# Biases added by VectorE instead of by thin matmuls, and half of the last weighted sum moved to TensorE

## The chip, the cores and the metric

The kernel runs on one core of one Trainium2 chip. The metric is device microseconds (us) of one execution, from the first instruction to the last. PE is TensorE, DVE is VectorE, ACT is ScalarE, POOL is GpSimd, SP is SyncE, which here only waits and issues transfers. A name such as PEq or SPq in a row is the engine's instruction queue.

## The reference

Four stages follow one another on 6250 tokens of 256 features, each of the form `x = x + stage(layernorm(x))`:

```python
# L0_gnn: edge features summed by source node, then a small MLP
agg = segment_sum(edge_attr, src) / maximum(counts, 1)
y = relu([x, agg, u] @ W1 + b1) @ W2 + b2
# L0_ffn: 8 experts of three layers each, weighted per token
w = softmax(x @ Wr + br)
h = relu(bn(x @ W1[e] + b1)); h = relu(bn(h @ W2[e] + b2))
y = sum_e w[:, e] * (h @ Wo[e] + bo[e])
# L1_gnn: messages of 100000 edges, batch norm, tanh
# L1_ffn: graph attention gives scores; the top 2 of 4 experts weigh
out = sum_e g[:, e] * (gelu(x @ W1[e] + b1[e]) @ W2[e] + b2[e])
```

## The kernel before

Each engine has its own program; semaphores order them. Tokens are taken in 13 groups of four tiles of 128 (`GROUPS`, `TG`). `X` holds all tokens in SBUF.

**The dense part** (L0_gnn's MLP and L0_ffn) is a software pipeline: `dense_turns` runs a "front" part of group 0, a loop of 12 turns ("both": the front of group i+1 woven into the experts of group i), and a "back" part. The weave is the hand-written list `order`, which PE, DVE and ACT all follow step by step. `first`, `second`, `third` are the three layers of an expert, `mlp1` and `mlp2` the two layers of the MLP, `turn1` and `turn2` transposes, `logits` the router, `gates` the transposes of the router's weights, `bias` the sum of the expert biases, `hand` the copy that hands the turned tokens to the experts. PE writes outputs in PSUM banks 6 and 7 in turn (`into_outputs`); DVE adds them to `X` (`added`):

```python
if kind == "mlp2":
    into_outputs(lambda j: [(ones[0:1, :], gb2r)] + [(HG[:, m, cols(j)], gw2[:, m, :]) for m in range(KG)])
if kind == "gates":
    for j in range(TG):
        mm = pe.transpose(bank[3][0:NX, cols(j)], gate_next[:, j, :], ident[:])
if kind == "bias":
    into_outputs(lambda j: [(gateT[:, cols(j)], bo)])
```

So `b2` of the MLP comes in as a matmul whose stationary operand has one row, and all eight `bo` as one of eight rows. At the end of a turn DVE norms the finished group into `xl3`, ACT stores it to DRAM (`s_xst` counts the stores), and DVE norms the next group (`s_xln`), works out the edge means (`s_at`), and goes on. Meanwhile POOL scatters edge records to DRAM with one indirect transfer an instruction (L814); this has nothing to do with the dense part, but POOL's next loop, which gathers the normed tokens for the messages of L1_gnn (L838), waits for `s_xst` of all groups, for the first records in `mring` (SP, L702, issued when SP's staging loop is through) and for the scatters ahead of it in its own program.

**The message parts** are a convolution (POOL gathers 832 times at L838; DVE makes one-hots and adds; PE multiplies), the last scatters, and the attention messages (POOL gathers 1072 times at L850 from `gat`), into which the matmuls of the last expert layer are woven. Their outputs, not yet weighted because the gates depend on all messages, are stored to DRAM (`experts_out`, 2 MB a group).

**The tail.** When the last messages are summed, DVE works out scores and gates (L1519 to L1589) and then `combine`, for each of 13 groups, adds four experts times four tiles, each by one `scalar_tensor_tensor` (L1600). The outputs come back through a ring of three slots (`YR`, `yring`, 2 MB each), fetched by SP (`fetch`, L746), which also stores `X` (`store`, L749) after `s_comb`:

```python
for e in range(NE):
    for j in range(TG):
        d.add(v.scalar_tensor_tensor(out=x_, in0=yring[slot][:, e, j, :], scalar=gate_, in1=x_, op0=ALU.mult, op1=ALU.add))
```

PE, ACT and POOL have nothing to do in the tail. SP issues the first three fetches after its last load of message records, while POOL still gathers.

Of the kernel before, what the change touches and what calls it, by code (L numbers as in the profile page):

```python
# [23 lines left out]
ALU = mybir.AluOpType  # L24
# [55 lines left out]
def build(nc, t, out):  # L80
# [61 lines left out]
    HP, YP = KG + NX * 2 * KD, 4 + 2 * NX  # L142

    ctx = ExitStack()
    with ctx:
# [74 lines left out]
        YR = 3  # L220
        yring = [rB.take(NE, TG, D) for _ in range(YR)]
# [9 lines left out]
        bo = rB.take(D, rows=NX)  # L231
        gb2r = rB.take(D, rows=1)
# [10 lines left out]
        rest1 = rS.ap[:, rS.at:rS.at + 2 * SC * EA].rearrange("p (c w) -> p c w", w=EA)  # L243
        xTb, xl3 = rS.take(KD, W), rS.take(TG, D)
# [21 lines left out]
        rows1 = rH.take(2 * SC, D)  # L266

# [34 lines left out]

        rA = Region("rA", 2 * W)
        lo0 = rA.take(g0.cols)
        rA.restart()
        attrT, gateT = rA.take(W, rows=EA), rA.take(W, rows=NX)
# [78 lines left out]
        def upper(a, w):  # L385
# [11 lines left out]
                   (gw1, by_k(gW1[0:D, :])), (gw1e, gW1[D:D + EA, :]), (gw2, by_k(t["L0_gnn_W2"])), (gb2r, row(t["L0_gnn_b2"])),  # L397
                   (brr, row(t["L0_ffn_br"])), (wr, by_k(t["L0_ffn_Wr"])), (bo, t["L0_ffn_bo"]), (wg[:], by_k(t["L1_ffn_W_gat"]))]
# [56 lines left out]
        s_pass = sem("pool_passed")  # L455
        s_vpass = sem("dve_passed")
        s_ppass = sem("pe_passed")
        s_spass = sem("sp_passed")
# [26 lines left out]
        s_gtp = sem("gates_turned")  # L485
        s_gT = sem("gates_in_sbuf")
# [43 lines left out]
        s_yin = [sem(f"outputs4_back{n}") for n in range(3)]  # L530
# [7 lines left out]
        free_again = [s_nhr, s_nb, s_nt, s_hr, s_yr, s_fhr, s_fyr] + s_yst  # L538
# [9 lines left out]
        def no_edge(a, g):  # L548
# [14 lines left out]
                 ("turn2", 0), ("first", 5), ("third", 4), ("logits", 0), ("second", 5), ("first", 6), ("third", 5), ("gates", 0),  # L563
                 ("second", 6), ("first", 7), ("third", 6), ("bias", 0), ("hand", 0), ("second", 7), ("first", 0), ("third", 7)]
        assert [e for k, e in order if k == "third"] == list(range(NX))
        HIDDEN = {"first": KD, "second": KD, "mlp1": KG}
        OUTS = {"third": 2, "mlp2": 2, "bias": 2}
        FRONT_H, FRONT_Y = KG + KD, 4
# [55 lines left out]
        def _(sp):  # L624
# [17 lines left out]
            for n, g in enumerate(graphs):  # L642
# [27 lines left out]
                def stage_pairs(first, last):  # L670

                    with sp.Fori(0, last - first) as i:
                        for s in range(2):

                            sp.wait_ge(s_sc[s], i * (16 * k) + (scattered + first * 16 * k))
                            sp.sem_inc(s_spass, 1)
                            stage(n, i * (2 * k) + (2 * first + s) * k, s)
# [30 lines left out]
            with sp.Fori(0, C1 - 1) as i:  # L708
                for s in range(2):
                    sp.wait_ge(s_g1[s], i * (16 * SC) + 16 * SC)  # L710
                    sp.sem_inc(s_spass, 1)
                    sp.wait_ge(s_oh1[s], i * SC + SC)
                    sp.sem_inc(s_spass, 1)
# [22 lines left out]
            with sp.Fori(0, C2 - 1) as i:  # L736
                for s in range(2):
                    sp.wait_ge(s_g2[s], i * (16 * SC) + 16 * SC)
                    sp.sem_inc(s_spass, 1)
                    sp.wait_ge(s_oh2[s], i * SC + SC)  # L740
                    sp.sem_inc(s_spass, 1)
# [1412 lines left out]
```

## Time and profile before

| what | value |
|---|---|
| median of 3 runs | 5562.64 us (5559.17 to 5563.71) |
| the profiled execution | 5563.95 us, span 5562.2 us |
| busy | PE 3959.8 us (71%), DVE 3095.8 (56%), ACT 1680.3 (30%), POOL 3962.6 (71%) |
| the dense part, 1229 to 2772 us | PE busy 1508 of 1543 us, DVE 487, POOL 1132 |
| the tail, 5438 to 5562 us | DVE busy 109 of 124 us, PE 1.2 |
| mean granted PE clock | 0.87 of full speed |

The four stages are limited by different engines, so the busy shares of the whole span say little; each stage has to be read on its own. Idle time of an engine that nobody waits for costs nothing. A matmul on 32-bit floats appears as two records in the trace, so eight matmuls are sixteen rows.

### The profile page before, as it was taken

To read this page: it belongs to the slowest core of one execution; us is meant where nothing else is said; L and a number is where in the kernel's file an instruction comes from. 1 tells how busy PE (TensorE), PEld (TensorE's weight loads), DVE (VectorE), ACT (ScalarE), POOL (GpSimd) and SP (SyncE) were. 2 spreads that over 40 slices of the span, in tenths; PEclk is the share of its full clock that TensorE was granted. 3 is DMA by queue.
4 is the path that set the end of the run, shared out by engine and by line. 5 is a ranking of instruction groups with operands and counts; after the bars stand their busy time and mean duration, and the time that the engine had idled before them with its cause. 6 is when DMAs were issued, how large, how long until landed. Compare 5 with 4: busy or idle time off the path is not lost.

```text
span 5562.2 us, 87099 instructions
## 1 busy us (share of the span) xinstructions
PE 3959.8 (71%) x21884; PEld 2621.4 (47%) x21885; DVE 3095.8 (56%) x8575; ACT 1680.3 (30%) x2884; POOL 3962.6 (71%) x4121
## 2 busy tenths in 40 slices
PE   0000096569999999999867676665778888888870
PEld 0000044545555555555555555554545555555650
DVE  7789878972332333323366666664744444444448
ACT  4886471002222222222211111110334434333330
POOL 2777777777777777777477777777777777777770
PEclk9999996568999999999988878887688898988875
DMA  8232425720000000000033333335021111111126
GB/s 290 51 56 52 123 49 126 194 74 7 7 11 7 7 7 6 10 6 6 27 103 103 103 102 104 103 103 111 2 27 28 28 32 28 30 30 30 30 53 217
DMA packets 498007, 345.16 MB, mean 62 GB/s; under 512 B 369848, under 2 KB 417358, under 8 KB 495598
## 3 DMA queue, kind: packets, MB, share of 16 engines
q0 software_dynamic: 144768, 148.57, 12.4%
q1 hardware_dynamic: 303416, 114.45, 8.2%
q10 hardware_dynamic: 49718, 81.13, 4.5%
q14 instruction: 87, 0.71, 0.0%
q8 instruction: 18, 0.29, 0.0%
HBM read 233.46 MB, written 109.57 MB: 62 GB/s over the span
## 4 chain that ended last, share of the span: by engine, by line
PE 37%; issue 18%; POOL 18%; DVE 15%; DMA 6%; ACT 3%; DVEq 1%; ACTq 1%; POOLq 0%; SPq 0%
PE psum L1918 14%; POOL rD L850 9%; PE psum L1932 9%; POOL rH L838 6%; PE psum L1854 4%; PE psum L2007 4%; DMA rH<-xl,mring 3%; POOL rec L814 3%; DMA rD<-gat,mring 2%; DVE rO L1170 2%; PE psum L2081 2%; DVE rX L997 1%; ACT rB L1624 1%; DVE rS L1169 1%; DVE rX L1600 1%
## 5 line engine op out<-in xcount | busy, mean ns | idle before, releaser
L814 POOL DMA_INDIRECT rec<-pring,iring x1422 | 1366.9, 961 | 439.2 <-issue 439.2
L850 POOL DMA_INDIRECT rD<-gat,mring x1072 | 1019.3, 951 | 349.5 <-issue 338.3
L838 POOL DMA_INDIRECT rH<-xl,mring x832 | 800.5, 962 | 327.2 <-issue 298.0
L814 POOL DMA_INDIRECT rec<-rD,iring x782 | 773.1, 989 | 342.7 <-issue 237.4
L2007 PE MATMUL psum<-rO,rH 128*128 128x128 f32 x3328 | 544.3, 332 | 336.0 <-DMA rH<-xl,mring 274.2
L2007 PEld LDWEIGHTS psum<-rO,rH 128*128 128x128 f32 x3328 | 504.9, 240 | 380.8 <-issue 245.9
L1228 DVE SCALAR_TENSOR_TENSOR rX<-psum,gate,rX 128x256 f32 (+1 forms) x416 | 181.2, 479 | 782.7 <-PE psum L1932 777.0
L1707 ACT ACTIVATE rH<-psum,bnf 128x512 f32<-128x512 f32 x416 | 323.7, 778 | 879.3 <-PE psum L1918 879.3
L1331 DVE TENSOR_TENSOR rB<-rB,psum 128x256 f32 x832 | 350.6, 421 | 344.3 <-PE psum L2007 232.8
L2081 PE MATMUL psum<-rB,rS 128*128 x832 | 482.0, 720 | 4.4 <-issue 4.4
L2089 PE MATMUL psum<-rS,rH 128*128 128x256 f32 x1664 | 421.1, 410 | 3.1 <-DVE ham L1466 3.0
L1918 PE MATMUL psum<-rH,rB 128*128 128x512 f32 x832 | 403.1, 630 | 0.9 <-ACT rH L1707 0.9
L1932 PE MATMUL psum<-rB,rH 128*128 128x256 f32 x1664 | 376.2, 379 | 0.9 <-ACT rH L1707 0.9
L1918 PE MATMUL psum<-rS,rB 128*128 128x512 f32 x832 | 375.7, 594 | 1.4 <-DVE rS L1282 1.4
L2089 PEld LDWEIGHTS psum<-rS,rH 128*128 128x128 f32 x1664 | 335.0, 206 | 60.9 <-issue 6.2
L1932 PEld LDWEIGHTS psum<-rB,rH 128*128 128x128 f32 x1664 | 316.1, 190 | 88.6 <-issue 49.3
L990 DVE TENSOR_TENSOR_SCAN psum<-rX,rE,psum 128x136 f32<-128x136 f32 (+4 forms) x250 | 319.2, 1292 | 46.4 <-ACT rX L1639 37.6
L1679 ACT ACTIVATE rS<-rS 128x128 f16<-128x128 f16 x192 | 75.9, 395 | 883.1 <-DVE rS L1101 883.0
L1826 PE MATMUL psum<-ones,rE 128*50 128x1 f32 x10 | 1.6, 230 | 449.5 <-DVEq L864 449.5
L1484 DVE TENSOR_REDUCE rD<-psum 128x64 f32<-128x192 f32 x134 | 47.8, 357 | 414.9 <-DMA rD<-gat,mring 257.2
L2117 PE MATMUL psum<-rD,rO 128*128 128x20 bf16 x3216 | 139.5, 176 | 172.3 <-DVEq L864 172.0
L1887 PE MATMUL psum<-rS,rO 128*128 128x66 bf16 x960 | 162.1, 240 | 131.8 <-DVE rO L1173 130.7
(311 smaller groups left out, 6968.3 us busy)
## 6 DMA issues: line engine op xcount, KB each, us to landing
rec<-rB SPq DMA_DIRECT2D x60, 528.0 KB, 14.8
rS<-rec ACTq DMA_DIRECT2D x120, 264.0 KB
rB<-experts_out SPq DMA_DIRECT2D x13, 2048.0 KB, 10.5
rD<-in_edge_attr SPq DMA_DIRECT2D x45, 544.0 KB
rec<-pring,iring POOLq DMA_INDIRECT x1422
rD<-gat,mring POOLq DMA_INDIRECT x1072
rH<-xl,mring POOLq DMA_INDIRECT x832
experts_out<-ham ACTq DMA_DIRECT2D x52, 256.0 KB
```

The lines of the kernel that those rows point to most:

```text
L814: pool.indirect_dma_start(into, bass.IndirectOffsetOnAxis(ap=iring[:, s, c:c + 1], axis=0), record, None).then_inc(s_sc[s], 16)
L838: pool.indirect_dma_start(rows1[:, s * SC + c, :], None, xl_d[:], bass.IndirectOffsetOnAxis(ap=mring[:, s, c * R1:c * R1 + 1], axis=0)).th ...
L850: pool.indirect_dma_start(r2[:, s, c * GW:(c + 1) * GW], None, gat_d[:], bass.IndirectOffsetOnAxis(ap=mring[:, s, c * R2:c * R2 + 1], axis ...
L990: v.tensor_tensor_scan(cums[j % 3][:, 0:T], masks[j][:, a:z], zeros[:, 0:T], start, ALU.add, ALU.add).then_inc(s_scan, 1)
L1331: d.add(v.tensor_tensor(a, a, sums_, ALU.add))
L1707: a.activation(into, bank[4 + hidden % 2], func, bias=bias, scale=scale).then_inc(s_hr, 1)
L1854: mm = pe.matmul(psum[:, c:z], value[:, j, :], where_[:, j, c:z], start=False, stop=False, skip_group_check=True)
L1918: mm = pe.matmul(bank[4 + hidden % 2], w_, x_, start=(n == 0), stop=(n == len(products) - 1))
L1932: mm = pe.matmul(bank[6 + b][:, j * D:(j + 1) * D], x_, w_, start=(n == 0), stop=(n == len(ps) - 1))
L2007: mm = pe.matmul(bank[4 + p_ % 4][:, at:at + P], rows1[:, s * SC + c, k * P:(k + 1) * P], oh[:, s * SC + c, :], start=True, stop=True)
L2081: mm = pe.matmul(bank[3 + u % 2], FW1[:, e, k, m * P:(m + 1) * P], big[:, k, bass.ds(past(g, W, 0), W)], start=(k == 0), stop=(k == KD - 1))
L2089: mm = pe.matmul(bank[5][:, j * D:(j + 1) * D], HB[:, (e % 2) * KF + k, (2 * m + j) * P:(2 * m + j + 1) * P], FW2[:, e, k, :], start=(k == ...
```

## The change

It does four things.

1. `mlp2` loses its one-row matmul; DVE adds `b2`, copied to all 128 partitions, to the group in `X` by one `tensor_tensor` after the first norm.
2. The steps `gates` and `bias` are taken out of `order`. `bo` lies on all partitions (1 MB, loaded by ACT when the edge sums are done; DVE waits for it, `s_bo`), and before each `third` DVE adds gate times `bo[e]` to each of the four tiles.
3. The ring has six slots: three more lie where the last layer's weights and hidden values were. SP issues the first fetches only when the last gathers have landed (`s_g2`).
4. In the tail the groups in odd slots (6 of 13) are weighed on PE: ACT multiplies the identity by each gate (`diag`, three buffers of 16), PE sums the four experts in PSUM banks 0 to 5 with `diag` as the stationary operand, DVE adds the two sums. The groups in even slots and the last one stay as they were.

```diff
-        YR = 3
-        yring = [rB.take(NE, TG, D) for _ in range(YR)]
+        YR = 6
+        yring = [rB.take(NE, TG, D) for _ in range(3)]
...
+        diag = [r.take(NE * TG, P) for r in (rO, rD, rG)]
...
             sp.wait_ge(s_fyp, GROUPS * 2 * NE)
             for b in range(2):
                 sp.wait_ge(s_yst[b], 16 * GROUPS * NE + FREE)
+            for s in range(2):
+                sp.wait_ge(s_g2[s], C2 * 16 * SC)
             for slot in range(YR):
                 fetch((None, slot), slot)
...
             v.wait_ge(s_xin, 32)
+            v.wait_ge(s_bo, 16)
             def dense(part, f, g, hid, y):
...
                 def added(kind, e):
                     nonlocal outs
+                    if kind == "third":
+                        if part != "front" or outs >= 2:
+                            v.wait_ge(s_yr, y(outs) + FREE)
+                            v.sem_inc(s_vpass, 1)
+                        for j in range(TG):
+                            x_ = gx(j)
+                            d.add(v.scalar_tensor_tensor(out=x_, in0=bo[:, e, :], scalar=gate[:, j, e:e + 1], in1=x_, op0=ALU.mult, op1=ALU.add))
+                        own()
...
                 if f:
                     norm(fx, xln, s_xln)
+                    x_ = X[:, bass.ds(past(f, TG, 0), TG), :]
+                    d.add(v.tensor_tensor(x_, x_, gb2r.unsqueeze(1).broadcast_to([P, TG, D]), ALU.add))
...
-                    if kind == "gates":
-                        v.wait_ge(s_gtp, past(f, 1, 1))
-                        v.tensor_copy(gateT, bank[3][0:NX, :]).then_inc(s_gT, 1)
...
             with v.Fori(0, ring_turns) as i:
-                d.enter(i, YR * NE * TG)
-                for slot in range(YR):
+                d.enter(i, YR // 2 * (NE * TG + 2))
+                for slot in range(0, YR, 2):
                     combine((i, slot, YR), i * 16 + 16, slot)
+                    for b in range(2):
+                        v.wait_ge(s_ptail, i * YR + (slot + b + 7))
+                        x_ = X[:, bass.ds(past((i, slot + 1, YR), TG, 2 * b), 2), :]
+                        d.add(v.tensor_tensor(x_, x_, bank[slot + b].rearrange("p (t d) -> p t d", d=D), ALU.add))
+                    signal(s_comb)
+                    v.sem_inc(s_padd, 1)
...
+            for s in range(SETS):
+                a.wait_ge(s_mm[s], CH0[-1] // SETS + FREE)
+            a.dma_start(flat(bo), t["L0_ffn_bo"].rearrange("(a e) d -> a (e d)", a=1).broadcast_to([P, NX * D])).then_inc(s_bo, 16)
...
+            with a.Fori(0, ring_turns) as i:
+                for slot in range(1, YR, 2):
...
+                    for j in range(TG):
+                        for e in range(NE):
...
+                            a.activation(diag[slot // 2][:, j * NE + e, :], ident[:], ACT.Identity, scale=gate_).then_inc(s_diag, 1)
...
-                        into_outputs(lambda j: [(ones[0:1, :], gb2r)] + [(HG[:, m, cols(j)], gw2[:, m, :]) for m in range(KG)])
+                        into_outputs(lambda j: [(HG[:, m, cols(j)], gw2[:, m, :]) for m in range(KG)])
...
-                    if kind == "bias":
-                        pe.wait_ge(s_gT, past(f, 1, 1))
-                        into_outputs(lambda j: [(gateT[:, cols(j)], bo)])
...
+            with pe.Fori(0, ring_turns) as i:
+                for slot in range(1, YR, 2):
+                    pe.wait_ge(s_yin[slot], i * 16 + 16)
+                    pe.sem_inc(s_ppass, 1)
+
+                    pe.wait_ge(s_padd, i * (YR // 2) + (slot // 2 + 1))
+                    pe.sem_inc(s_ppass, 1)
+                    for j in range(TG):
+                        pe.wait_ge(s_diag, i * (YR // 2 * NE * TG) + (slot // 2 * NE * TG + (j + 1) * NE))
+                        for e in range(NE):
+                            mm = pe.matmul(bank[slot - 1 + j // 2][:, j % 2 * D:(j % 2 + 1) * D], diag[slot // 2][:, j * NE + e, :], yring[slot][:, e, j, :], start=(e == 0), stop=(e == NE - 1))
+                        if j % 2:
+                            mm.then_inc(s_ptail, 1)
```

PE's program in a turn of the dense loop, before, from the end of `third` of expert 6 on (rB,rA is the eight-row matmul of `bias`; REGISTER_ALU belongs to a wait):

```order
L1932 MATMUL psum<-rB,rH 128x256 x4
L1928 REGISTER_ALU
L1932 MATMUL psum<-rB,rH 128x256 x4
L1928 REGISTER_ALU
L1932 MATMUL psum<-rB,rA 128x256 x2
L1928 REGISTER_ALU
L1932 MATMUL psum<-rB,rA 128x256 x2
L1980 REGISTER_ALU
L1916 REGISTER_ALU
L1918 MATMUL psum<-rH,rB 128x512 x4
```

and now, at the same place:

```order
L1979 MATMUL psum<-rB,rH 128x256 x4
L1975 REGISTER_ALU
L1979 MATMUL psum<-rB,rH 128x256 x4
L2021 REGISTER_ALU
L1963 REGISTER_ALU
L1965 MATMUL psum<-rH,rB 128x512 x4
```

The four eight-row matmuls between two experts are gone, and with them two waits for a free output bank. DVE's program at the start of a turn, before, from the edge means (L1243) to the copies of `turn1` (L1248, L1250):

```order
L1243 TENSOR_SCALAR rB<-rS,cmx 128x64
L859 REGISTER_ALU
L1222 ISA
L1224 REGISTER_ALU
L1228 ISA
L1228 SCALAR_TENSOR_TENSOR rX<-psum,gate,rX 128x256
L1228 ISA
L1228 SCALAR_TENSOR_TENSOR rX<-psum,gate,rX 128x256
```

and now:

```order
L1272 TENSOR_SCALAR rB<-rS,cmx 128x64
L877 REGISTER_ALU
L1241 ISA
L1245 ISA
L1245 SCALAR_TENSOR_TENSOR rX<-rS,gate,rX 128x256
L1245 ISA
L1245 SCALAR_TENSOR_TENSOR rX<-rS,gate,rX 128x256
L1245 ISA
L1245 SCALAR_TENSOR_TENSOR rX<-rS,gate,rX 128x256
L1245 ISA
L1245 SCALAR_TENSOR_TENSOR rX<-rS,gate,rX 128x256
```

Four additions from SBUF (rS holds `bo`) now stand between the edge means and the additions of the outputs. SP's program at the end, from its loop of record loads on, before:

```order
L742 DMA mring<-rec 128x16
L736 REGISTER_ALU
L736 COMPARE_AND_BRANCH
L746 DMA rB<-experts_out 128x4096 x3
L757 UNCONDITIONAL_BRANCH
```

and now:

```order
L756 DMA mring<-rec 128x16
L750 REGISTER_ALU
L750 COMPARE_AND_BRANCH
L760 DMA rB<-experts_out 128x4096 x3
L760 DMA rS<-experts_out 128x4096 x2
L760 DMA rH<-experts_out 128x4096
L773 UNCONDITIONAL_BRANCH
```

Six fetches are issued in a row where three were.

## Rows read from the trace of the kernel before

**Rows 1.** Busy time by stretch, the middle turn: engines, granted clock, DMA share, GB/s.

```profile
1909.75:2025.90 116.15, 115.00 (x378) 66.83 (x377) 38.32 (x125) 29.07 (x39) 88.10 (x93) 0.99 0.05 7
```

**Rows 2.** Timeline where the dense part ends: SP, POOL, DVE.

```profile
2726.48 0.81 SPq L702 DMA_DIRECT2D mring<-rec  x2
...
2773.84 0.98 POOL L838 DMA_INDIRECT rH<-xl,mring  x1 [49.78 <-issue]
...
2772.67 11.15 DVE L1303 MEMSET rB<- 128x13312 f32 x1 [2.96 <-issue]
```

**Rows 3.** Waits of POOL from 3850 to 5430: us in total, times, longest us.

```profile
POOL rD L850 <- issue: 338.3, 1055, 2.1
```

**Rows 4.** Timeline of DVE: an addition with a repeated operand, a group in the tail.

```profile
4042.10 1.02 DVE L1414 TENSOR_TENSOR rD<-rG,att 128x832 f32<-128x832 f32 x1
...
5495.36 6.42 DVE L1600 SCALAR_TENSOR_TENSOR rX<-rB,rE,rX 128x256 f32 x16 [0.48 <-DVE rX L1600]
```

**Rows 5.** The chain that ended last, near its end: start us, us, what.

```profile
5423.41 12.66 DMA rD<-gat,mring
...
5466.31 0.38 DVE rE L1589
...
5551.46 6.42 DVE rX L1600 x16
```

**Rows 6.** Busy time by stretch in the tail, and the fetches' time to landing.

```profile
5500.00:5510.00 10.00, 0.00 (x0) 0.00 (x0) 8.55 (x22) 0.00 (x0) 0.00 (x0) 0.50 1.00 390
...
DMA to landing us min/median/max: 9.8/10.5/26.7
```

**Rows 7.** Timeline of PE in that turn: start us, us, engine, line, operation.

```profile
1915.73 0.69 PE L1932 MATMUL psum<-rB,ones 1*128 1x256 f32 x2
...
1925.83 3.60 PE L1918 MATMUL psum<-rH,rB 128*128 128x512 f32 x8
...
1950.66 5.36 PE L1918 MATMUL psum<-rH,rB 128*128 128x512 f32 x8
...
1959.29 3.62 PE L1932 MATMUL psum<-rB,rH 128*128 128x256 f32 x16
1962.74 0.60 PE L1968 MATMUL psum<-ident,gate_next 128*8 128x128 f32 x4
...
1973.59 2.17 PE L1932 MATMUL psum<-rB,rA 8*128 8x256 f32 x8
```

**Rows 8.** Timeline where the second gathers begin: SP's load, POOL's first gather.

```profile
4058.25 0.80 SPq L735 DMA_DIRECT2D mring<-rec  x2
...
4060.84 1.04 POOL L850 DMA_INDIRECT rD<-gat,mring  x1 [5.36 <-DMA mring<-rec]
```

**Rows 9.** Timeline of the last message turns: POOL, DVE, SP.

```profile
5393.36 0.94 POOL L850 DMA_INDIRECT rD<-gat,mring  x1 [0.30 <-issue]
...
5395.81 0.36 DVE L1484 TENSOR_REDUCE rD<-psum 128x64 f32<-128x192 f32 x1 [2.64 <-DMA rD<-gat,mring]
...
5398.15 0.32 DVE L871 TENSOR_TENSOR rD<-rD 128x160 f32<-128x160 f32 x1
5398.36 0.94 POOL L850 DMA_INDIRECT rD<-gat,mring  x1 [0.30 <-issue]
...
5407.86 1.48 SPq L746 DMA_DIRECT2D rB<-experts_out  x3
```

**Rows 10.** ACT's nearest operation by line: ns min/median/max.

```profile
L1679 ACT ACTIVATE rX<-rX x192: 386/401/403, 684.9 to 860.9; 128x128 f16<-128x128 f16 x192
```

**Rows 11.** Busy time by stretch where PE starts after a pause at 1229.

```profile
1229.00:1232.00 3.00, 2.89 (x4) 1.18 (x4) 0.00 (x0) 0.00 (x0) 2.39 (x3) 0.50 0.03 2
1232.00:1235.00 3.00, 3.00 (x6) 0.93 (x5) 0.00 (x0) 0.56 (x1) 2.35 (x3) 0.70 0.11 13
```

**Rows 12.** Timeline of DVE and POOL around a copy.

```profile
2092.53 0.69 DVE L1282 COPY rS<-rD 128x1024 f32<-128x1024 f32 x1
2092.59 1.46 POOL L814 DMA_INDIRECT rec<-pring,iring  x1 [0.31 <-issue]
```

More of the change, by code:

```diff
@@ L141, in build @@
     Q = NX * KD
-    HP, YP = KG + NX * 2 * KD, 4 + 2 * NX
+    HP, YP = KG + NX * 2 * KD, 2 + 2 * NX
     ctx = ExitStack()
@@ L230, in build @@
         attr = rB.take(TG, EA)
-        bo = rB.take(D, rows=NX)
-        gb2r = rB.take(D, rows=1)
+        gb2r = rB.take(D)
         brr = rB.take(NX, rows=1)
@@ L266, in build @@
         rows1 = rH.take(2 * SC, D)
+        rS.restart()
+        yring += [rS.take(NE, TG, D) for _ in range(2)]
+        rH.restart()
+        yring.append(rH.take(NE, TG, D))
+        assert len(yring) == YR
         rG = Region("rG", 3328)
@@ L301, in build @@
         prow, wrep = rO.take(3, P), rO.take(D)
+        rO.restart()
+        rD.restart()
+        rG.restart()
+        diag = [r.take(NE * TG, P) for r in (rO, rD, rG)]
         rA = Region("rA", 2 * W)
@@ L305, in build @@
         rA.restart()
-        attrT, gateT = rA.take(W, rows=EA), rA.take(W, rows=NX)
+        attrT = rA.take(W, rows=EA)
         rA.restart()
@@ L529, in build @@
         s_yst = pair("outputs4_stored")
-        s_yin = [sem(f"outputs4_back{n}") for n in range(3)]
+        s_yin = [sem(f"outputs4_back{n}") for n in range(YR)]
+        s_gates = sem("gates_ready")
+        s_diag = sem("gate_diagonals")
+        s_ptail = sem("outputs4_weighed")
+        s_padd = sem("outputs4_weighed_added")
         s_comb = sem("outputs4_added")
@@ L562, in build @@
                  ("second", 2), ("first", 3), ("third", 2), ("mlp2", 0), ("second", 3), ("first", 4), ("third", 3), ("second", 4),
-                 ("turn2", 0), ("first", 5), ("third", 4), ("logits", 0), ("second", 5), ("first", 6), ("third", 5), ("gates", 0),
-                 ("second", 6), ("first", 7), ("third", 6), ("bias", 0), ("hand", 0), ("second", 7), ("first", 0), ("third", 7)]
+                 ("turn2", 0), ("first", 5), ("third", 4), ("logits", 0), ("second", 5), ("first", 6), ("third", 5),
+                 ("second", 6), ("first", 7), ("third", 6), ("hand", 0), ("second", 7), ("first", 0), ("third", 7)]
         assert [e for k, e in order if k == "third"] == list(range(NX))
         HIDDEN = {"first": KD, "second": KD, "mlp1": KG}
-        OUTS = {"third": 2, "mlp2": 2, "bias": 2}
-        FRONT_H, FRONT_Y = KG + KD, 4
+        OUTS = {"third": 2, "mlp2": 2}
+        FRONT_H, FRONT_Y = KG + KD, 2
         def steps(part):
@@ L760, in _ @@
                     sp.wait_ge(s_comb, i * YR + (slot + 1))
[L761 removed]
+                    sp.sem_inc(s_pass, 1)
                     store((i, slot, YR))
@@ L786, in _ @@
             pool.sem_inc(s_mask, 2)
+            pool.sem_inc(s_ptail, 6)
+            pool.sem_inc(s_padd, 3)
             pool.sem_inc(s_pair, 4)
@@ L1964, in dense @@
                         mm.then_inc(s_lg, 1)
-                    if kind == "gates":
-                        pe.wait_ge(s_gt, past(f, 1, 1))
-                        for j in range(TG):
-                            mm = pe.transpose(bank[3][0:NX, cols(j)], gate_next[:, j, :], ident[:])
-                        mm.then_inc(s_gtp, 1)
-                    if kind == "bias":
-                        pe.wait_ge(s_gT, past(f, 1, 1))
-                        into_outputs(lambda j: [(gateT[:, cols(j)], bo)])
                     if kind == "first":
```

35 lines of the change are left out of this document (20 added, 15 removed).

## The prediction, made before the changed kernel was run

> **What bounds the kernel now.** I read the profile's slices first, to see that the stages have different limits, then the busy time by stretch, then timelines at the seams. In the dense part PE is the limit: a turn of 116.15 us holds 115.00 us of PE work at nearly full clock, and only 38.32 us of DVE work [rows 1]. But the chain of waits through the whole program changes hands where that part ends. POOL has finished the scatters ahead of the first gather and then stands idle for 49.78 us until the last normed tokens are stored: its first gather is at 2773.84 [rows 2]. From there on POOL hardly pauses: in the attention messages its 1055 pauses between gathers sum to 338.3 us, 0.32 each, and none is longer than 2.1 us [rows 3], and it waits for little else. So what the message parts see of a faster dense part is only how much sooner POOL begins. In the tail DVE is the limit: a group takes 6.42 + 0.48 = 6.90 us [rows 4], thirteen of them end at 5557.9, and behind them are 4.3 us of the last store [rows 5]. The engines of the DMA are at a share of 1.00 there, with 390 GB/s [rows 6].
>
> **The dense part, PE.** In `mlp2` the first of the one-row matmuls starts at 1915.73 and the next step at 1925.83: 10.10 us for 8 rows of one and 32 of 128 [rows 7]. Sixteen rows of 128 take 1962.74 - 1959.29 = 3.45 us, or 0.2156 us each, so 32 of them need 6.90 us: 3.2 us saved. `bias` takes 2.17 us, and I add 0.1 for the joint: 2.3 us saved. The `gates` transposes are 0.60 us busy, about 0.45 us on the path. Together **5.95 us a turn**, in 12 turns and the front.
>
> **The dense part, DVE.** Added are 32 additions of 256 elements a turn. In the tail the same operation, also from SBUF, takes 6.42 / 16 = 0.40 us [rows 4], so each `third` is preceded by 1.6 us, 1.9 with its two waits. DVE has 78 us of idle time in a turn [rows 1], and the additions need nothing of PE, so they run while DVE would wait for the outputs. The exception is the start of a turn. There PE waits for the edge means, and the addition of `b2` now stands ahead of them. 832 elements with a repeated operand take 1.02 us [rows 4]; 1024 take 1.25 in proportion. PE waits that much longer: **1.2 us a turn lost**. The four additions behind it delay the release of the output bank and the copies of `turn1` by 1.9 us more, but PE has an expert layer of 3.45 us ahead of `third` 1 and another ahead of `mlp1`; if that cover were gone, it would be 1.9 us a turn. Less to do for DVE are the copy of the turned gates and the two additions of `bias`.
>
> Net 5.95 - 1.2 = 4.75 us in each of 12 turns: 57 us. In the front the same 5.95 us go, and DVE now waits for `bo`: 1 MB, at half to two thirds of what a 2 MB fetch takes (9.8 us, [rows 6]), lands 5 to 7 us behind the last edge sums, and DVE's adding of these sums covers part of it. I take 3 us lost, front +3. Sum **60 us**, the dense part done at about 2713. Below: if the clock drops once more in each turn. One drop is in the trace, on a stretch right behind the small router matmuls: 5.36 us for eight rows that take 3.60 at 1925.83 [rows 7], 1.8 us a turn. PE's longer wait at the turn's start might bring a second one: 60 - 22 = 38 us. If the drop at the router goes instead: 82 us.
>
> **What comes through.** The scatters do not depend on PE. They end at 2773.84 - 49.78 = 2724.06, and SP loads the first message records at 2726.48 [rows 2], an issue that also follows the scatters and not PE. At the second gathers the same load is issued at 4058.25 and POOL begins at 4060.84, 2.6 us on [rows 8]. So POOL begins at 2729.1 at the earliest: 2773.84 - 2729.1 = **44.7 us**. DVE's 11.15 us of clearing [rows 2] must be through some 10 us after POOL's start, as before; with the dense part done 45 us sooner it is, and 60 leaves 15 us spare. I take 44.7; 38 is the low end, 49.8 (no wait for the load) the upper.
>
> **The last gathers.** Before, three fetches of 2 MB are issued at 5407.86, while POOL still issues gathers. The last is issued at 5423.41 and DVE can go on 12.7 us later [rows 5]. Without the fetches the distance is 2.45 us (5393.36 to 5395.81, [rows 9]). The new wait `s_g2` puts the fetches behind the last gathers: **10.2 us** saved on the path that sets the end. Behind the waiting SP are only the fetches themselves, hidden by the 31 us from the messages' end to the first addition (5436.07, where the chain's transfer ends, to 5466.7 and the 0.5 us before the first addition, [rows 5]).
>
> **The tail.** Call the landing of the last gather 0. SP issues six fetches. A fetch of 2.10 MB with a store of 0.52 MB takes 9.8 us at least [rows 6], which at 385 GB/s is 6.8 us of transfer and 3 of latency; the 390 of [rows 6] is my ground for 385. So the six land at 8 to 36 us, DVE's first addition is at 31. DVE then needs for a pair of groups 6.42, two sums of 512 elements (0.8 each, twice the 256 of [rows 4]) and a pause of 0.48: 8.5 us for 13.8. If DVE stayed the limit: 6 x 8.5 + 6.9 = 58 for 90.7 us, 32.7 saved less 3 for the start of PE, **29 to 32**. ACT's nearest operation is 0.40 us [rows 10], 6.4 us for 16, ahead of PE. PE needs 32 rows of 0.2156 = 6.9 us a group at full clock, 13.8 at half. Where it started after a pause, at 1229, the clock was at half, and full within 5 us [rows 11]. So the first group takes about 9 us, and DVE waits some 4 us for it.
>
> Then the ring. Groups 6 to 12 can be fetched only as slots come free, with a store each: 7 x 2.62 MB = 18.4 MB, 47.7 us at 385. The first of these is issued at 38.5 and flows from 42, so the last lands at about 90, the one for PE's last group at 83. PE, by then paced by the transfers and at half clock when each group starts, is done with that at 92.5; DVE adds it by 94 and the last group by 100.5. Before, the same distance was 122. The tail saves **21.5 us**: what DVE gives up, the transfers take back in part. Upper end 30 (transfers keep up), lower -2: PE at half clock throughout ends its sixth group at 33 + 6 x 13.8 = 116, and the end is 124.
>
> **Sum.** 44.7 + 10.2 + 21.5 = 76.4 us off a span of 5562.2; the profiled execution is 1.3 us over the median of 5562.64, so the prediction against the median is 5562.6 - 76.4 = **5486 us**.
>
> **Rivals.** (a) The dense part's gain falls short of POOL's, because of DVE at the turn's start or the clock: 38 us or less, down to 60 - 22 - 23 = 15 if both a second drop and the 1.9 us are paid in every turn. DVE's idle time speaks against it. Time 5493 to 5516. (b) The tail is limited by DVE and not by transfers: 5478; the share of 1.00 speaks against it. (c) PE stays at half clock in the tail: 5510; against it is [rows 11]. (d) All of the 60 us comes through: 5471. It can't, since the scatters end at 2724, unless POOL had slack later. (e) Slower than before: POOL, on which everything now hangs, is held up by DVE's new additions. A copy of 1024 elements on DVE stretches the POOL instruction that starts with it to 1.46 us [rows 12], where 0.94 is usual [rows 9]. If each of the 13 x 33 = 429 new additions held POOL for its 0.40 us, the scatters would end 170 us later, at 2894, and the kernel would be 5562.6 + 170 - 49.8 - 31.7 = 5651; it is slower from 0.19 us an addition on. Against it: a `tensor_tensor` of two SBUF inputs (L871) begins at 5398.15 and POOL's instruction at 5398.36 takes 0.94 us, like the others [rows 9].
>
> The Trainium skill (page "SBUF — State Buffer", section "Who interferes with whom") says that a DVE instruction with two SBUF inputs contends with a GpSimd instruction that reads SBUF, though not with one that only writes. By that rule the new additions are of the harmful kind if the scatter's instruction reads its offsets there, and rival (e) would be the outcome; L871 at 0.94 us speaks for the harmless kind. For copies the trace agrees, with 1.46 us.
>
> **How the numbers follow.** The forecast, POOL's 44.7 with the tail at 15 to 30, has 0.68; (a) 0.12, (b) 0.08, (c) 0.06, (d) 0.02, (e) 0.02, the rest 0.02 for pauses of the message parts that shift. 44.7 + 10.2 + 30 and 8 us of fewer pauses of POOL give 5470; the upper end takes in (c) and the nearer half of (a). Outside lie the rest of (a), 0.05, (e), half of (d) and what I can't name: **5470 to 5510**. What a measurement can tell from no change is 0.2%, 11 us; only (e) and double mishaps come near it: faster 0.96, same 0.02, slower 0.02.
>
> **What would show it.** A turn of the dense loop near 111.4 us, with PE idle over 1.2 us longer ahead of the edge means' transposes; one short stretch at half clock in it. POOL's first L838 gather near 2729 with an idle time of some 5 us before it, the dense part ended near 2713. DVE's first look at the last gathers 2.5 us after the last issue. In the tail six fetches in a row, a DMA share near 1 from the first to the last fetch, and DVE waiting for PE in the first pair and again in the last two. The prediction is wrong if POOL's instructions grow longer in the dense part, if POOL starts later than 2735, or if DVE never waits in the tail.

## The result, and the profile after

The changed kernel takes 5526.33 us, the median of four runs (5523.70 to 5534.56), beside 5562.18 for the kernel before on the same chip. The ratio is 0.9937, with a 95% interval of 0.9922 to 0.9952: 35.9 us saved, where 76.4 were forecast. The direction was right; the time lies 40 us above the forecast and outside its range. The profiled execution took 5524.31 us, its span is 5522.5.

The first view is the group of scatters on POOL, which the prediction took as fixed: line, engine and operation, tiles and count, then busy time, mean of one in ns, and idle time. First the kernel before:

```profile
L814 POOL DMA_INDIRECT rec<-pring,iring x1422 | 1366.9, 961 | 439.2 <-issue 439.2
```

The same group after:

```profile
L832 POOL DMA_INDIRECT rec<-pring,iring x1422 | 1397.3, 983 | 439.1 <-issue 439.1
```

The idle time is the same, the busy time is 30.4 us more. The timeline of the changed kernel at the seam (start, length, what; the idle time before it in brackets) shows where that arrives:

```profile
2757.86 11.15 DVE L1329 MEMSET rB<- 128x13312 f32 x1 [2.95 <-issue]
2759.74 0.81 SPq L716 DMA_DIRECT2D mring<-rec  x2
2762.28 0.98 POOL L856 DMA_INDIRECT rH<-xl,mring  x1 [4.98 <-DMA mring<-rec]
```

In [rows 2] POOL stood idle for 49.78 us ahead of this gather. Now it waits 4.98, just for the load of the message records, and 2.5 us lie between that load and the gather, as forecast. But the gather is at 2762.28 and not at 2729. The dense part, whose end DVE's memset marks, was over at 2757.86 instead of 2772.67: 14.8 us sooner, not 60. Both halves of the step failed, and either alone would have kept the gather within a few us of here: the scatters end at 2757.3, the dense part at 2757.9. The chain of waits that ends last has moved with it. Its shares by engine, before and then after:

```profile
PE 37%; issue 18%; POOL 18%; DVE 15%; DMA 6%; ACT 3%; DVEq 1%; ACTq 1%; POOLq 0%; SPq 0%
```

```profile
POOL 50%; issue 22%; DMA 11%; PE 8%; DVE 5%; SPq 3%; ACT 1%; POOLq 0%; DVEq 0%; ACTq 0%
```

One turn of the dense loop by windows (us, then busy time and count of PE, its weight loads, DVE, ACT and POOL, then granted clock, DMA share, GB/s):

```profile
1856.30:1971.80 115.50, 110.05 (x356) 65.33 (x355) 50.05 (x155) 29.05 (x39) 88.36 (x90) 0.96 0.05 8
```

In [rows 1] PE was busy 115.00 of 116.15 us. Now it works 5 us less, but a turn is only 0.7 us shorter: 116.25 before and 115.5 now, the mean of the 12 intervals between the copies from rD to rS (L1282, now L1308). Most of even that lies in the first interval; over the other eleven it is 116.5 and 116.3. The rest is idle time of PE, at one place. DVE's and PE's timeline at the start of that turn:

```profile
1862.43 0.18 DVE L1316 COPY gate<-gate_next 128x32 f32<-128x32 f32 x1 [0.22 <-DVE rS L1224]
1865.75 0.75 DVE L1214 BATCH_NORM_STATS2 lnst<-rX 128x6 f32 x2 [3.13 <-issue]
1868.22 0.75 DVE L1214 BATCH_NORM_STATS2 lnst<-rX 128x6 f32 x2 [1.71 <-issue]
...
1873.67 1.97 PE L1948 MATMUL psum<-ident,rD 128*128 128x128 f32 x8 [4.78 <-DVEq L882]
1876.31 1.03 PE L1990 MATMUL psum<-ident,rB 128*64 128x128 f32 x4 [0.67 <-DVEq L882]
```

The copy of the gates is the last instruction of DVE's loop body, the statistics are the first. Between them DVE stands still for 3.13 us, and again for 1.71 us in the middle of four equal instructions that wait for nobody. "issue" means that no semaphore explains it. Before, these four came in one row, 0.79 us after the copy:

```profile
1878.57 1.41 DVE L1196 BATCH_NORM_STATS2 lnst<-rX 128x6 f32 x4 [0.79 <-DVE gate L1290]
```

PE pays with 4.78 us, and the two slices around it have a granted clock of 0.76 and 0.53, where the kernel before had 1.00 at this place:

```profile
1868.55:1873.36 4.81, 0.34 (x1) 0.00 (x0) 4.22 (x22) 0.78 (x1) 3.59 (x5) 0.76 0.08 10
1873.36:1878.17 4.81, 3.83 (x14) 2.85 (x15) 4.04 (x12) 0.60 (x1) 3.90 (x4) 0.53 0.02 1
```

What DVE waits for shows in the DMA queues between 1277 and 2658 us. Before, the instruction queues read, then after:

```profile
q8 instruction: 3, 0.05, 0.0%
q14 instruction: 3, 0.02, 0.0%
```

```profile
q14 instruction: 57, 0.47, 0.1%
q8 instruction: 4, 0.07, 0.0%
```

From 3 packets in twelve turns to 57, about five a turn. In this turn two of the five start as DVE's two pauses run or begin, at 1863.7 and 1866.4, and one right behind them, at 1868.8. Not every "issue" is such a stall: DVE's additions from PSUM (L1255) show 522.4 us of it, in place of 777.0 us of "PE psum" before. That is still the wait for PE's outputs, put down elsewhere because another wait now precedes it.

A stretched scatter, and what DVE does beside it:

```profile
2104.36 0.96 POOL L832 DMA_INDIRECT rec<-pring,iring  x1 [0.30 <-issue]
2105.55 1.23 DVE L1265 TENSOR_TENSOR rX<-rX,rB 128x1024 f32 x1
2105.62 1.99 POOL L832 DMA_INDIRECT rec<-pring,iring  x1 [0.31 <-issue]
2107.92 0.96 POOL L832 DMA_INDIRECT rec<-pring,iring  x1 [0.30 <-issue]
2108.40 1.67 DVE L1245 SCALAR_TENSOR_TENSOR rX<-rS,gate,rX 128x256 f32 x4 [0.45 <-DVE rB L1272]
...
2112.96 2.11 POOL L832 DMA_INDIRECT rec<-pring,iring  x1 [0.30 <-issue]
2112.97 1.66 DVE L1245 SCALAR_TENSOR_TENSOR rX<-rS,gate,rX 128x256 f32 x4
```

The scatter that starts 0.07 us behind the addition of `b2` takes 1.99 us, 1.03 more than its neighbours. One that starts 0.35 us behind it takes less:

```profile
2337.70 1.22 DVE L1265 TENSOR_TENSOR rX<-rX,rB 128x1024 f32 x1
2338.05 1.70 POOL L832 DMA_INDIRECT rec<-pring,iring  x1 [0.30 <-issue]
```

Both end 0.83 us after the addition has ended. In all 45 cases that the traces of the changed kernel and of its variants below hold, with the scatter 0.06 to 1.01 us behind the addition, it is 0.83 or 0.84. So the scatter is held until the addition is through, and what it loses depends on where in the addition it begins; one that begins before the addition, or with it (0.02 us behind), keeps its 0.96 or nearly. Of the scatters between 1900 and 2140 us 32 overlap a row of four additions of expert biases: 19 keep 0.96 us, and two that start together with such a row exceed 2.1. Additions from PSUM and the statistics alone leave every scatter there at 0.96 or 0.97.

The tail went as forecast. The chain at its end, and the six groups of PE:

```profile
5481.66 19.36 DMA rH<-experts_out
5501.57 8.87 PE psum L2187 x32
5510.60 0.70 DVE rX L1638
5511.78 6.42 DVE rX L1626 x16
```

```profile
5453.20 9.74 PE L2187 MATMUL psum<-rB,rO 128*128 128x256 f32 x32 [27.89 <-ACT rO L1865]
5462.78 7.07 PE L2187 MATMUL psum<-rS,rD 128*128 128x256 f32 x32
...
5501.57 8.86 PE L2187 MATMUL psum<-rH,rG 128*128 128x256 f32 x32 [3.61 <-DMA rH<-experts_out]
```

From DVE's first look at the last gathers (5420.82) to its last addition (5518.20) are 97.4 us; 121.8 before, 100.5 forecast. The first group takes 9.74 us where the second takes 7.07, with a granted clock of 0.73 in the mean, and the last fetch holds PE and through it DVE. [rows 4, 6] answer to this: a group is still 6.42 us, but six of 13 are no longer DVE's. The look at the last gathers comes 3.4 us after their last issue (5417.38), 12.7 in [rows 5].

### The profile page after: what moved, and what is told of

It is laid out like the page before. It is cut to its first block, busy times and chain, and to the rows that moved or that the text cites. A ratio compares the mean times of both kernels' runs of the same rounds, so it can differ in the third digit from the quotient of the medians.

```text
span 5522.5 us, 87430 instructions
## 1 busy us (share of the span) xinstructions
PE 3939.2 (71%) x21816; PEld 2638.9 (48%) x21817; DVE 3221.0 (58%) x8881; ACT 1707.5 (31%) x2980; POOL 3993.5 (72%) x4121
## 4 chain that ended last, share of the span: by engine, by line
POOL 50%; issue 22%; DMA 11%; PE 8%; DVE 5%; SPq 3%; ACT 1%; POOLq 0%; DVEq 0%; ACTq 0%
POOL rec L832 34%; POOL rD L868 10%; POOL rH L856 7%; PE psum L2048 4%; DMA rH<-xl,mring 3%; DMA rD<-rA 3%; DMA rD<-gat,mring 2%; PE psum L2122 2%; DMA rec<-rD,iring 2%; SPq L648 1%; PE psum L1901 1%; DMA mring<-rec 1%; PE psum L2158 0%; DVE rD L887 0%; DVE rD L889 0%
## 5 line engine op out<-in xcount | busy, mean ns | idle before, releaser
L832 POOL DMA_INDIRECT rec<-pring,iring x1422 | 1397.3, 983 | 439.1 <-issue 439.1
L1255 DVE SCALAR_TENSOR_TENSOR rX<-psum,gate,rX 128x256 f32 (+1 forms) x416 | 181.1, 479 | 602.2 <-issue 522.4
```

Of the source, the lines that this page charges most:

```text
L832: pool.indirect_dma_start(into, bass.IndirectOffsetOnAxis(ap=iring[:, s, c:c + 1], axis=0), record, None).then_inc(s_sc[s], 16)
L1255: ins = v.scalar_tensor_tensor(out=x_, in0=bank[6 + b][:, j * D:(j + 1) * D], scalar=gate[:, 2 * b + j, e:e + 1], in1=x_, op0=ALU.mult, op ...
```

## The experiments

All kernels were timed in five rounds beside the kernel before. Three sets ran on different chips, with medians before of 5562.9, 5565.4 and 5565.8 us.

**The two halves of the change.** The tail alone (the ring of six, PE's share, the late first fetch) on the kernel before:

> The kernel before with the ring of six, the weighing on PE and the later first fetch, and nothing of the dense part. The trace of the changed kernel splits its 40 us in three: about 6 from an earlier second round of gathers, 9 from the last gathers, 24 from the tail. If the parts are independent this kernel keeps the last two: 5562 - 33 = 5529 us, with POOL's first gather of the convolution still near 2773.8 and its scatters at a mean of 961 ns. Rival: the gain of the tail depends on the dense part's earlier end; then it stays above 5540.

Measured: 5538.36 us (5532.05 to 5543.23), ratio 0.9957 [0.9944, 0.9970]. The profiled execution has a span of 5530.5, scatters at 963 ns and its first gather at 2773.4. In that execution 31.7 us are saved, about what was expected, but it is one of the two fastest of six: the median is 6 us higher and misses its expectation by 9, with a spread of 11 us that no view explains. So the tail is worth 25 to 32 us by itself.

The dense part alone (all hunks but those):

> The changed kernel with the tail and the ring of the kernel before: the dense part's share alone. Theory A (POOL's scatters stretched by DVE's additions to 983 ns, and DVE's loop reloading its code each turn): first gather at 2762, 11.6 us of which 6 survive the second round of gathers: 5562 - 6 = 5556 us. Rival (the dense part is worth what was forecast and the tail loses it): 5562 - 45 = 5517.

Measured: 5555.55 us, ratio 0.9988 [0.9980, 0.9997], scatters at 984 ns, 57 instruction packets in the dense part. The dense half, from which 44.7 us were expected, is worth 7. With the tail's 25 that makes 32 of the 35.9 us. Whatever went wrong is in the dense half, and it does not need the tail.

**DVE's code moved.** DVE's loop over the dense turns has 249 instructions before and 293 after. What if the place of these in its code makes the pauses?

```diff
             v.wait_ge(s_xin, 32)
             v.wait_ge(s_bo, 16)
+            for _ in range(55):
+                v.sem_inc(s_vpass, 1)
```

> The changed kernel with 55 more semaphore increments on DVE just ahead of its dense loop, which shift the loop of 293 instructions in DVE's code. Theory A, code part: the packets of the instruction queue in the dense part fall from 58 to under 10, the gap of 3.13 and 1.71 us in the first norm of a turn is back to 0.8, a turn takes 111.4 us instead of 115.5, and the dense part ends near 2710; but POOL's scatters (983 ns) still end at 2757, so that the first gather stays at 2762 and the time at 5526 within 3. The reload may appear in the loop over the second convolution instead (65 packets there in the kernel before), where POOL hides it. Rival 1 (the stall is a wait for another engine): no change in the gap, 5526. Rival 2 (the dense part's end sets the first gather): 5526 - 40 = 5486.

Measured: 5514.89 us (5511.71 to 5515.58), ratio 0.9913 [0.9900, 0.9926]. Its instruction packets in the dense part, and the same place in a turn:

```profile
q14 instruction: 3, 0.02, 0.0%
```

```profile
1961.30 0.18 DVE L1318 COPY gate<-gate_next 128x32 f32<-128x32 f32 x1 [0.22 <-DVE rS L1224]
1962.16 1.41 DVE L1214 BATCH_NORM_STATS2 lnst<-rX 128x6 f32 x4 [0.68 <-DVE gate L1318]
```

Fifty-five instructions that only count up a semaphore remove both pauses. A turn takes 112.19 us, the dense part ends at 2720.3 instead of 2757.9, and POOL gains nearly nothing from it: scatters at 982 ns, first gather at 2760.1. That is the second cause seen alone. The 11.4 us between the medians were not expected. The two traces differ by 8.7: 2.2 come from the first gather, 5.2 from a shorter way to the second gathers (1288.0 us, 1293.2 in the changed kernel), 1.3 from behind them. That distance varies between 1285 and 1293 over all kernels here. It was 1287.0 before the change, and most of the 6.2 us to 1293.2 shows as POOL's waits for PE in the first gathers, 24.6 us in place of 18.6; what makes those longer stays open.

The counter-test keeps the delay and restores the place: 128 increments in place of 55.

> The changed kernel with 128 semaphore increments ahead of DVE's dense loop in place of 55: the loop stands at the same place within a block of 128 instructions (8 KB, the mean size of a packet of the instruction queue) as in the changed kernel. If the place in such blocks makes the reload, the gaps of 3.1 and 1.7 us are back in every turn, some 58 instruction packets in the dense part, a turn of 115.5 us, and the time is 5526. If the increments themselves cured it (another start, another phase against the other engines) or the loop's blocks are larger: 3 packets, 112.2 us, 5515.

Measured: 5543.37 us (5530.38 to 5548.05), ratio 0.9953 [0.9935, 0.9972]. The pauses are back, with 57 packets:

```profile
1880.86 0.75 DVE L1214 BATCH_NORM_STATS2 lnst<-rX 128x6 f32 x2 [3.13 <-issue]
1883.05 0.75 DVE L1214 BATCH_NORM_STATS2 lnst<-rX 128x6 f32 x2 [1.44 <-issue]
```

A turn takes 115.9 us. So neither the delay nor another phase against the other engines is the cure: it is the place. The time missed its expectation by 17 us, since the 128 increments set the first turn back by 14.2 us (1271.7 to 1285.9), and without spare time the dense part, over at 2776.4, decides again.

The same can be had in the kernel before, where another loop is in the bad place: its loop over the second round of messages has 65 packets, the changed kernel's 5.

```diff
             v.wait_ge(s_xin, 32)
+            for _ in range(80):
+                v.sem_inc(s_vpass, 1)
```

> The kernel before with 80 semaphore increments on DVE ahead of its dense loop. By the places in the code, its loop over the second convolution (356 instructions) then fits in blocks already held, and the 65 instruction packets between 4060 and 5400 us fall to about 5, as in the changed kernel. POOL bounds that part (it waits for nothing of DVE's in both), so the time should only move by what the increments delay the dense part: at about 0.1 us each 8 us later, 5563 + 8 = 5571. If the reload cost time there: 13 turns by up to 4 us less, 5520 to 5555. If the places in the code are not what decides: 65 packets still.

Measured: 5575.88 us (5571.94 to 5582.00), ratio 1.0016 [1.0006, 1.0025]. Between 4100 and 5390 us the kernel before has 62 packets and this one 2, but the gathers of that part take 1363.8 us from first to last, beside 1362.6. A reload under the cover of POOL costs nothing that can be seen. (The shift by 55 puts that loop of the changed kernel in the bad place too, with 65 packets.) The loss is the delay of the increments: the first gather at 2779.5, 5.7 us late, and 6 more by the second ones.

**What stretches POOL.** The addition of `b2` given back to PE, the code still shifted:

```diff
-                    d.add(v.tensor_tensor(x_, x_, gb2r.unsqueeze(1).broadcast_to([P, TG, D]), ALU.add))
...
-                        into_outputs(lambda j: [(HG[:, m, cols(j)], gw2[:, m, :]) for m in range(KG)])
+                        into_outputs(lambda j: [(ones[0:1, :], gb2r[0:1, :])] + [(HG[:, m, cols(j)], gw2[:, m, :]) for m in range(KG)])
```

> The same shift of DVE's code, and the bias of the second layer added by PE's matmul of one row again, in place of DVE's addition of 1024 elements a row. Theory A, contention part: a scatter of POOL that meets that addition takes 1.84 us instead of 0.96 (two seen), 13 of them give back about 12 us: scatters end near 2745, first gather near 2750, time 5526 - 12 = 5514. If the additions of the expert biases alone stretch the scatters: 5526. If the stretch has nothing to do with DVE: scatters stay at 983 ns and the dense turn of 112.9 us is hidden: 5526.

Measured: 5500.57 us (5497.89 to 5504.23), ratio 0.9887 [0.9874, 0.9900]; first gather at 2747.8.

```profile
L832 POOL DMA_INDIRECT rec<-pring,iring x1422 | 1383.3, 973 | 439.2 <-issue 439.2
```

With the addition (the kernel with the shift alone) it is 1396.3 us: by subtraction the 13 additions cost POOL 13.0 us. They did not hold it for 1.0 us each. Most meet a scatter as this one does:

```profile
1968.46 1.23 DVE L1267 TENSOR_TENSOR rX<-rX,rB 128x1024 f32 x1
1968.82 1.69 POOL L832 DMA_INDIRECT rec<-pring,iring  x1 [0.30 <-issue]
```

Summed over the 13, the scatters that overlap them lose 6.7 us. The other half lies at the additions of the expert biases, whose rows stretch scatters by 23.8 us in the kernel with the shift alone and by 17.6 here: when DVE's and POOL's instructions meet differently, the same rows cost less. PE is slower for its extra matmuls by 1.2 us a turn (113.41), and the kernel is faster by 14 us, where 12 were expected.

Is it the amount that DVE reads, or the length of one instruction? Four in place of one:

```diff
-                    x_ = X[:, bass.ds(past(f, TG, 0), TG), :]
-                    d.add(v.tensor_tensor(x_, x_, gb2r.unsqueeze(1).broadcast_to([P, TG, D]), ALU.add))
+                    for j in range(TG):
+                        x_ = fx(j)
+                        d.add(v.scalar_tensor_tensor(out=x_, in0=gb2r, scalar=1.0, in1=x_, op0=ALU.mult, op1=ALU.add))
```

> The changed kernel with DVE's code shifted by 55, and the second layer's bias added by four operations of 256 elements a row (two SBUF inputs and a constant factor, the form of the expert biases' additions) in place of one of 1024. If what counts is how long a single instruction of DVE runs (POOL gets in between two), a turn's share of the stretch falls from 1.08 us to 4 x 0.04 = 0.15: scatters 973 ns, first gather near 2748, time near 5502. If it is the elements that DVE reads: 982 ns, 2760, 5515.

Measured: 5503.29 us (5501.41 to 5504.44), ratio 0.9884 [0.9863, 0.9905], first gather at 2745.3.

```profile
L832 POOL DMA_INDIRECT rec<-pring,iring x1422 | 1381.8, 972 | 438.9 <-issue 438.9
```

The same with plain additions, `v.tensor_tensor(x_, x_, gb2r, ALU.add)`:

> As the kernel before it in this list, but the four operations are plain additions of two tensors, the form of the single addition. If the length of one instruction counts: as that kernel, 973 ns and 5502. If the form counts (the plain addition of two tensors holds POOL, the scaled one does not): 982 ns, first gather 2760, 5515, while the kernel before it has 973.

Measured: 5502.62 us (5499.67 to 5507.57), ratio 0.9884 [0.9863, 0.9906], scatters at 972 ns. Neither the form nor the elements count, but how long a single instruction runs. The work of the long addition is still done, and its price is gone: the scatters that overlap the 13 rows of four pieces lose nothing in sum in either trace, also those that begin 0.36 us into a row, where the long addition costs 0.73. Cutting is no safeguard by itself, though. The rows of the expert biases have the same shape and still hold some scatters for 0.77 to 1.15 us, as above.

Last, the state which the sum of the prediction assumed. This kernel leaves out the additions of both biases, so its outputs are not the reference's:

> The changed kernel with DVE's code shifted by 55 instructions and neither bias added: the 32 additions of the expert biases a turn and the addition of the second layer's bias are left out of the computation. This is the state that the sum of the prediction assumed. If the two prices (stretched scatters and reloaded code) are all that it missed, POOL's scatters are at 961 ns again and end near 2726, the first gather starts at 2731 and the time is 5500.6 - 17 = 5484 us. If something else is missing: 5500 and the scatters still above 970 ns, or the first gather later than 2740 with them at 961.

Measured: 5488.45 us (5485.40 to 5490.21), ratio 0.9858 [0.9837, 0.9878].

```profile
L832 POOL DMA_INDIRECT rec<-pring,iring x1422 | 1366.6, 961 | 439.2 <-issue 439.2
...
2724.76 0.96 POOL L832 DMA_INDIRECT rec<-pring,iring  x1 [0.30 <-issue]
2730.69 0.98 POOL L856 DMA_INDIRECT rH<-xl,mring  x1 [4.97 <-DMA mring<-rec]
```

With both causes gone the scatters end at 2725.7 and the first gather is at 2730.7; forecast were 2724.1 and 2729.1. The time is 2.4 us from the forecast. Against the kernel with four scaled additions (1381.8), the short additions cost 15.2 us. The 52 of `b2` cost nothing, so it is 0.04 for each of the 416 of the expert biases.

**The tail taken apart**, on the kernel with four scaled additions (5503.29 us). First without the new wait of SyncE:

```diff
-            for s in range(2):
-                sp.wait_ge(s_g2[s], C2 * 16 * SC)
             for slot in range(YR):
                 fetch((None, slot), slot)
```

> The kernel with the shifted code and the second layer's bias in four scaled additions (5503 us), but SyncE no longer waits for the last gathers ahead of its first six fetches. In the kernel before three such fetches in front made the last gathers take 12.7 us instead of about 3; six are queued now. If the contention is what the wait avoids, DVE's look at the last gathers comes 12 to 20 us later and the time is 5510 to 5520. But the six groups' data land earlier too, and the tail that follows moves data at full rate: if the bytes bound the whole stretch, what the fetches take from the gathers they give back, and the time stays at 5503 within 3.

Measured: 5521.20 us (5520.31 to 5524.36), ratio 0.9923 [0.9910, 0.9937], just above the 5510 to 5520 that contention would give. SyncE issues its first fetch at 5388.06, and DVE's last two looks at gathered rows are late:

```profile
5404.61 0.36 DVE L1511 TENSOR_REDUCE rD<-psum 128x64 f32<-128x192 f32 x1 [10.36 <-DMA rD<-gat,mring]
...
5419.40 0.36 DVE L1511 TENSOR_REDUCE rD<-psum 128x64 f32<-128x192 f32 x1 [11.54 <-DMA rD<-gat,mring]
```

With the wait the last of these is at 5398.11, 21.3 us sooner. Of that 5.2 us lie ahead of the second gathers (4034.6 against 4039.8) and have nothing to do with the wait, so it is worth 16 us at this place. The kernel is 18 us faster, so nothing is given back: the fetches have 31 us of DVE's other work to hide in.

Then the ring and the wait kept, with DVE weighing all 13 groups:

> The same kernel (5503 us) with the ring of six and the wait for the gathers kept, but DVE weighs all 13 groups, and PE and ScalarE have no part in the tail. A group costs DVE 6.42 us, and 13 of them with the gaps of the kernel before 90 us where the tail of the changed kernel takes 66: 5503 + 24 = 5527. If the ring's depth was worth most of the gain and not the sharing: under 5512.

Measured: 5527.28 us (5526.27 to 5531.74), ratio 0.9937 [0.9923, 0.9950].

```profile
5493.97 6.42 DVE L1629 SCALAR_TENSOR_TENSOR rX<-rS,rE,rX 128x256 f32 x16 [0.48 <-DVE rX L1629]
5500.86 6.51 DVE L1629 SCALAR_TENSOR_TENSOR rX<-rS,rE,rX 128x256 f32 x16 [0.48 <-DVE rX L1629]
```

Group follows group after 0.48 us, with no wait for a fetch. The sharing is worth 24 us, the depth of the ring nothing without it.

## Why the prediction was wrong

- **What bounds the kernel, PE's savings: right.** 5.95 us a turn were to be taken off PE. With no bias added a turn takes 110.15 us, 6.1 less than before. With the additions and the code shifted it is 112.19, 111.4 forecast, and PE's wait for the edge means' transposes grows from 0.54 to 1.54 us; 1.2 more was said.
- **The dense part's net gain: wrong.** 57 us in 12 turns were forecast and 9 came; the start of the loop is 6 us sooner, where 3 were put down. The step counted what DVE's new instructions take to run, and not that they lengthen its loop in the code. The shift gives back 3.3 us of each turn. That PE's wait might drop its clock a second time was in the low end, 1.8 us a turn. It did: the two groups of transposes behind the wait take 1.97 and 1.03 us in place of 1.09 and 0.60. But that followed a wait of 4.8 us, which comes from the code. With the code shifted, and the wait near the forecast one, they take 1.09 and 0.60.
- **"The scatters do not depend on PE": true, and the failing step.** They depend on DVE. The forecast put their end at 2724; it came at 2757.3. Some 30 us of that are stretched scatters, the rest a start 3.4 us later. Rival (e) named the mechanism, with 0.40 us an addition and a threshold of 0.19, at 0.02. Measured are, by subtraction, 1.0 us for the long addition and 0.04 for a short one, 0.07 on average over 429: the kind of harm was right, the size a sixth of it, so it halved the gain and did not turn it. A rival between nothing and the full price was missing. Two of the prediction's own signs of being wrong came: POOL's instructions grew longer, and POOL started later than 2735.
- **The row that I set against rival (e) could not speak.** L871 in [rows 9] is 0.32 us long and starts 0.21 us before POOL's instruction, so 0.11 us of it were left. If such an addition holds POOL's instruction until 0.83 us behind its own end, as `b2`'s does, that makes 0.94 us, just the length seen. The copy in [rows 12], 0.69 us long and stretching POOL by 0.5, was the nearer row.
- **The rule.** The Trainium skill's page "SBUF — State Buffer", section "Who interferes with whom", which the prediction cited for the harmful kind, says that a DVE instruction with two SBUF inputs contends with a GpSimd instruction that reads SBUF. The trace agrees: additions with one input in PSUM leave scatters at 0.96 us, those with two from SBUF do not. The copy of [rows 12], which the prediction counted for this rule, has one SBUF input and is no case of it. What was off is the price of full length for every addition: it is paid only for what is left of one when a POOL instruction meets it.
- **The 11.6 us at the first gather became 6 at the last.** Half was lost in the first round of messages. No experiment settled that distance.
- **The last gathers, 10.2 us: right.** 9.2 in the changed kernel (3.4 us from last issue to look, 2.45 forecast); taking the wait away in the new kernel costs 16 to 18, with six fetches in front and not three.
- **The tail, 21.5 us: right in mechanism, 3 us low.** 24.4 in the trace, 24.0 by taking the sharing away. The transfers went at 401 GB/s between 5500 and 5510, 385 was taken. DVE waits for PE in the first pair (3.9 us, 4 forecast) and in the last, but not in the one before it.
- **The sum.** Of the 40 us missed, the medians in their order give 11.4 for the code, 11.6 for the long addition, 14.8 for the short ones, 37.9 in all; 2.4 remain. The medians of the kernel before differ by up to 3.6 between the sets, so no term is better than that, and of the code's 11.4 most is not explained. The first gather, where the step failed, adds up without them: it is at 2762.3, with the code shifted at 2760.1, with `b2` in four pieces as well at 2745.3, with no bias at 2730.7, and 2729.1 was forecast. There the code's place costs 2 us and DVE's additions 29. The kernel with no bias saves 77.0 us on its own median before, 76.4 forecast; that this is so close is in part luck, as 43.2 came at the first gather (44.7) and 34.1 behind the last one (31.7).

Of the versions run that compute the whole reference, the three fastest can't be told apart: PE adds `b2` (0.9887), or DVE adds it in four pieces of either form (0.9884), each with the shifted code. That is some 25 us under the changed kernel.

## What to carry to other kernels

When a change gives DVE work with both inputs in SBUF while POOL issues indirect transfers on the critical path, price it at POOL: by how much of one instruction is left to run when POOL's begins, not by the total. Cutting one addition of 1.23 us into four took 14.5 us off the scatters, 6.7 of them at the addition itself and the rest because later rows met POOL differently. And when a loop body grows, look at the instruction queue's packets in that stretch before and after: some 5 a turn where there were none is a stall, here at the loop's back edge, which a shift of the code can cure or move to another loop. An engine off the bound is harmless only if nothing that it does can hold up an instruction on the bound.

## What was not expected of the hardware

- A loop of 293 instructions on DVE reloads its code in every turn or never, by its place: 57 packets and 115.5 us a turn, 3 packets and 112.19 us when shifted by 55, 57 again when shifted by 128. The packets of this queue are 8.2 KB each (0.69 MB in 84). The Trainium skill (page "Runtime: NRT & Kernel Launch", section "Instruction fetch mechanics") says that a taken branch whose target is outside the current window of two pages forces a fetch before execution goes on, with blocks of 16 KiB. The pause at the back edge agrees; the size differs for this queue, while that of the other, q8, has 16 KB packets (0.29 MB in 18).
- The half-clock stretch behind the router's small matmuls can vanish. With `b2` in four pieces a turn takes 110.04 us in the mean, and eight of its eleven full turns have a granted clock of 1.00 throughout; with the single addition every turn has the stretch. The kernel with the single addition, then this one, by windows (the router's matmuls end in the first row of each):

```profile
1914.42:1919.10 4.68, 4.68 (x30) 4.32 (x28) 1.75 (x4) 0.00 (x0) 3.46 (x5) 0.98 0.07 8
1919.10:1923.77 4.67, 4.67 (x10) 2.65 (x10) 2.62 (x9) 0.23 (x1) 3.75 (x4) 0.50 0.03 1
1923.77:1928.44 4.67, 4.67 (x10) 2.08 (x9) 0.00 (x0) 1.58 (x3) 3.45 (x5) 0.79 0.03 1
```

```profile
1904.27:1908.85 4.58, 4.58 (x27) 4.15 (x25) 1.75 (x4) 0.55 (x1) 3.36 (x5) 1.00 0.06 6
1908.85:1913.43 4.58, 4.58 (x21) 3.04 (x21) 2.20 (x9) 1.01 (x2) 3.67 (x4) 1.00 0.04 4
```

PE has the same program in both and is busy throughout these rows. Turns whose clock stays up take 109.4 to 109.7 us, turns with the stretch 111 to 113, and that is nearly all of the 2.15 us between the two means; why the clock stays up was not tried.
